# A graph kernel on eight cores: x in a ring of rows, list sums beside the adj stream, own adj columns transposed inside the pair search

**Trace summary.** The page is one execution under the profiler, slowest core; times in us unless marked ns, Lnnn a source line. Parts: engine busy times, 40 slices in busy tenths (PEclk is TensorE's granted clock), DMA queues, the critical chain, the costliest instruction groups (busy, mean ns, idle before and its releaser), DMA issues.

```text
span 264.0 us, 2925 instructions; the slowest of 8 cores (256.5 to 264.0 us)
## 1 busy us (share of the span) xinstructions
PE 141.3 (54%) x990; PEld 82.8 (31%) x990; DVE 159.3 (60%) x416; ACT 106.2 (40%) x170; POOL 100.2 (38%) x74
## 2 busy tenths in 40 slices
PE   0000123343354097835000469859896999999930
PEld 0000101122232033203000267337665875444400
DVE  4079675964455767999300896797656793275060
ACT  1419987766668940400000000855435522042110
POOL 5970000300000182288883188888888300000000
PEclk9999999999999999965555555999998899999995
DMA  8854999999999999363577089987674400000002
GB/s 221 259 181 130 278 300 294 314 293 315 336 321 349 318 342 255 64 98 50 109 216 149 19 191 314 203 117 115 103 117 85 73 24 0 0 2 0 5 1 86
DMA packets 13874, 43.89 MB, mean 166 GB/s; under 512 B 3673, under 2 KB 3673, under 8 KB 11069
## 3 DMA queue, kind: packets, MB, share of 16 engines
q1 hardware_dynamic: 6400, 26.22, 32.1%
q0 software_dynamic: 7104, 17.24, 30.0%
q10 hardware_dynamic: 348, 0.17, 0.3%
HBM read 52.07 MB, written 0.52 MB: 199 GB/s over the span
## 4 chain that ended last, share of the span: by engine, by line
PE 28%; DMA 26%; ACT 13%; DVE 11%; issue 9%; POOL 5%; SPq 4%; ACTq 0%; POOLq 0%; DVEq 0%
DMA v<-in_x 12%; PE bank L606 10%; DMA stage<-in_adj 6%; ACT a L808 5%; DMA roll_t<-in_roll 5%; PE bank L590 4%; DMA e_pair<-in_pairs,e_pid 4%; PE bank L573 4%; POOL v L450 3%; PE bank L613 3%; PE bank L705 3%; SPq L372 2%; ACT own L830 2%; DVE nbr_u L1022 2%; SPq L379 1%
## 5 line engine op out<-in xcount | busy, mean ns | idle before, releaser
L450 POOL DMA_INDIRECT v<-in_x,nbr_u x32 | 53.8, 1680 | 17.9 <-DMA v<-in_x,nbr_u 9.5
L1022 DVE FIND_INDEX8 nbr_u<-eights,stage 128x8 uint32<-128x2056 f32 x16 | 36.7, 2294 | 0.0
L531 PE MATMUL bank<-ones_h,a 128*128 128x1 f16 x224 | 8.2, 166 | 45.2 <-ACT a L808 45.2
L606 PE MATMUL bank<-v,w_all 128*128 128x512 f32 x64 | 28.6, 592 | 0.0
L808 ACT ACTIVATE a<-stage 128x2048 fp8e4<-128x2048 f32 x14 | 26.8, 1911 | 2.1 <-DMA stage<-in_adj 2.1
L531 PEld LDWEIGHTS bank<-ones_h,a 128*128 128x128 fp8e4 x224 | 7.1, 105 | 50.2 <-ACT a L808 50.1
L573 PE MATMUL bank<-gbuf,spread 128*128 128x512 f32 x32 | 20.7, 734 | 2.6 <-DVE v L1122 2.0
L469 POOL DMA_INDIRECT gbuf<-in_x,rest_i x16 | 17.9, 1116 | 7.9 <-PE bank L573 4.4
L903 ACT ACTIVATE e_sm<-e_sm 128x1 f32<-128x1 f32 x1 | 0.2, 203 | 49.5 <-DVE e_sm L1252 49.5
L590 PE MATMUL bank<-r_list,s_list 128*128 128x128 f16 x256 | 19.8, 228 | 0.0
L1021 DVE TENSOR_TENSOR stage<-stage,off_diag 128x128 f32<-128x128 f32 x16 | 4.6, 289 | 23.5 <-ACT a L808 23.5
(11 more groups left out here) (305 smaller groups left out, 308.7 us busy)
## 6 DMA issues: line engine op xcount, KB each, us to landing
stage<-in_adj SPq DMA_DIRECT2D x16, 1024.0 KB, 9.4
v<-in_x SPq DMA_DIRECT2D x8, 512.0 KB, 13.2
own_t<-in_adj SPq DMA_DIRECT2D x2, 1024.0 KB, 16.6
stage<-in_wq_t SPq DMA_DIRECT2D x1, 1024.0 KB
stage<-in_wk_t SPq DMA_DIRECT2D x1, 1024.0 KB
v<-in_x,nbr_u POOLq DMA_INDIRECT x32
out_dram<-x_own SPq DMA_DIRECT2D x2, 256.0 KB, 2.9
gbuf<-in_x,rest_i POOLq DMA_INDIRECT x16
```

The source lines that it names most:

```text
L450: pool.indirect_dma_start(v32[:, t, :], None, x_pad, bass.IndirectOffsetOnAxis(ap=u32(nbr_u[:, t, s:s + 1]), axis=0), bounds_check=N - 1, ...
L531: last = pe.matmul(bank[:, 4, j:j + 1], tile[:, blk(j)], ones_h[:, 0:1], start=(J == 0 and j == 0), stop=(J == NT - 1), skip_group_check=True)
L606: last = pe.matmul(bank[:, b, :], w_all[:, t, blk(b)], v32[:, t, :], start=(t == 0), stop=(t == NT - 1))
L1022: dve.max_index(nbr_u[:, J, :], eights[:, 0, :], stage[:, J % NS, :]).then_inc(found, 1)
```

**Timings so far.**

| what | value |
|---|---|
| time, three runs | 269.14 us median (264.09 to 274.76) |
| the profiled execution's own time | 265.82 us |
| its span (slowest core; cores 256.5 to 264.0) | 264.0 us |
| PE busy | 141.3 us, 54% |
| DVE (VectorE) busy | 159.3 us, 60% |
| ACT (ScalarE) busy | 106.2 us, 40% |
| POOL (GpSimd) busy | 100.2 us, 38% |
| DMA | 43.89 MB, 166 GB/s over the span |
| chain that ended last, by engine | PE 28%, DMA 26%, ACT 13%, DVE 11%, issue 9% |

**Task.**

```python
def L0(x, adj, pairs, Wq, bq, Wk, bk):           # 2048 rows of 512, 10000 pairs, 8 heads
    sub, obj = pairs[:, 0], pairs[:, 1]
    q = (x[sub] @ Wq.T + bq).reshape(-1, 8, 64)
    k = (x[obj] @ Wk.T + bk).reshape(-1, 8, 64)
    att = ((q * k).sum(-1) / np.sqrt(64)).T
    scores = jnp.zeros((8, n, n)).at[:, sub, obj].set(att)
    scores = jnp.where((1.0 - adj).astype(bool)[None], -jnp.inf, scores)
    scores = scores.at[:, di, di].set(1e-07)     # the diagonal
    return jax.nn.softmax(scores, axis=2).sum(axis=0) / 8 @ x

def L1(x, C, A):
    a = (A + A.T) * 0.5 + eye
    dinv = a.sum(1) ** -0.5
    return C @ (dinv[:, None] * a * dinv[None, :]) @ x
x = layernorm(x + L0(x, adj, ...))
x = layernorm(x + L1(x, adj, adj))
```

**Change tried.** x no longer lies in v32 to be scaled and added to in place. It comes through a ring of six row tiles (`xr`), ScalarE writes the scaled rows straight into PSUM, and the matmul of the rest rows adds to them there; the two direct gathers go to v32, the first as a plain gather into cleared memory, the second with an add. The own adj columns (`own_t`) are loaded after the fourth adj tile, into the half of v32 that is not yet in use. Six list sums stand between the steps of `find`, two between the steps of `match`; the transposes of the own columns move from the stream into `match`. The rest lists are made in three batches instead of two. The diagonal and roll come in one small transfer, and the pairs in one padded transfer, at the head of SyncE's queue.

```diff
-ADD_GAP = 3
+ADD_GAP = 2
-        NG = 6
+        NG = 7
-        own_t = sb("own_t", [P, OT, N], F32)
+        NX = 6
+        xr = sb("xr", [P, NX, D], F32)
+        own_t = v32[:, NT // 2:NT, :].rearrange("p t d -> p (t d)").rearrange("p (b n) -> p b n", b=OT)
-        lists = {S0: lbuf[:, 0, :], S0 + 1: lbuf[:, 1, :], S1: flat[:, 0:2 * N], S1 + 1: flat[:, 2 * N:4 * N],
+        lists = {S0: lbuf[:, 0, :], S0 + 1: lbuf[:, 1, :], S1: lbuf[:, 0, :], S1 + 1: lbuf[:, 1, :],
-        BATCHES = ((0, 8), (8, 16))
+        BATCHES = ((0, 2), (2, 9), (9, 16))
-        LIST_ORDER = (S0, S0 + 1, S1, S1 + 1, 0, 1, RS, RS + 1)
+        LIST_ORDER = (0, 1, S0, S0 + 1, S1, S1 + 1, RS, RS + 1)
+        SUM_AT = {4: 0, 5: 1, 7: S0, 8: S0 + 1, 11: S1, 12: S1 + 1}
...
         # SyncE
             def load_x(c):
-                sp.dma_start(v32[:, 2 * c:2 * c + 2, :], x_tiles[:, 2 * c:2 * c + 2, :]).then_inc(x_in[c], 16)
-
+                if 2 * c >= NX:
+                    sp.wait_ge(scaled, 2 * c + 2 - NX)
+                at = 2 * c % NX
+                sp.dma_start(xr[:, at:at + 2, :], x_tiles[:, 2 * c:2 * c + 2, :]).then_inc(x_in[c], 16)
+
+            sp.dma_start(facts_t[:], facts).then_inc(facts_in, 16)
+            sp.dma_start(pair_i[0:64], pairs_2.rearrange("q (n c) -> q n c", c=2)).then_inc(pairs_in, 16)
             for J in range(NT):
                 load_tile(J)
-            for c in range(4):
+                if J == 3:
+                    for b in range(OT):
+                        sp.dma_start(own_t[:, b, :], adj2[blk(b), 1, :]).then_inc(l_in[b], 16)
+            for c in range(NX // 2):
                 load_x(c)
-            for b in range(OT):
-                sp.dma_start(own_t[:, b, :], adj2[blk(b), 1, :]).then_inc(l_in[b], 16)
-            for c in range(4, NT // 2):
-                load_x(c)
-            sp.wait_ge(summed, LIST_ORDER.index(S1 + 1) + 1)
+            sp.wait_ge(cast, NT)
+            sp.wait_ge(found, NT)
...
         # GpSimd
             def add_first(t):
-                pool.wait_ge(scaled, t + 1)
+                if t == NT // 2:
+                    pool.wait_ge(cleared, 6)
                 pool.wait_ge(found, t + 1)
-            pool.wait_ge(cast, NT // 2)
             gather_list(S0)
             gather_list(S0 + 1)
+            for h in range(2):
+                pool.memset(v32[:, 4 * h:4 * h + 4, :], 0.0).then_inc(cleared, 1)
+            pool.wait_ge(summed, OT)
+            pool.memset(v32[:, NT // 2:NT, :], 0.0).then_inc(cleared, 1)
             gather_list(S1)
             gather_list(S1 + 1)
-            pool.wait_ge(cleared, 2)
-            for t in range(6):
-                gather_x(t)
             gather_list(RS)
             gather_list(RS + 1)
-            gather_x(6)
+            pool.wait_ge(cleared, 5)
+            for t in range(9):
+                gather_x(t)
             pool.wait_ge(pid_set, 1)
             (the gather of e_pair)
-            gather_x(7)
+            gather_x(9)
+            gather_x(10)
             pool.wait_ge(idx_set, 1)
-            pool.wait_ge(summed, LIST_ORDER.index(S1 + 1) + 1)
...
         # TensorE
             def row_sums(t):
                 pe.wait_ge(rest_in[t % NG], 16 * (t // NG + 1))
                 pe.wait_ge(spread_set, t + 1)
-                if t == 0:
-                    pe.wait_ge(rest_idx, NB_)
-                if t >= 2:
-                    pe.wait_ge(v_set, t - 1)
-                pe.matmul(bank[:, 2 + t % 2, :], spread[:, t % 4, :], gbuf[:, t % NG, :], start=True, stop=True).then_inc(s_mm, 1)
+                pe.wait_ge(scaled, t + 1)
+                pe.matmul(bank[:, 2 + t % 2, :], spread[:, t % 4, :], gbuf[:, t % NG, :], start=False, stop=True,
+                          skip_group_check=True).then_inc(s_mm, 1)
...
             for q in range(QP):
                 match(q)
+                if 2 <= q < 2 + NT // 2:
+                    own_columns(q - 2)
...
             row_sums(3)
-            project_edges()
             own_weights(0)
             own_weights(1)
+            project_edges()
+            own_weights(2)
             row_sums(4)
             (the products of the scores)
-            own_weights(2)
+            own_weights(3)
             row_sums(5)
-            own_weights(3)
             row_sums(6)
...
         # ScalarE
             def scale_x(t):
                 if t % 2 == 0:
                     act.wait_ge(x_in[t // 2], 16)
+                if t == 0:
+                    act.wait_ge(primed, 1)
+                if t >= 2:
+                    act.wait_ge(v_set, t - 1)
                 act.wait_ge(coef_set, batch_of[t] + 1)
-                act.activation(v32[:, t, :], v32[:, t, :], ACT.Copy, scale=row(RATIO)[:, t:t + 1]).then_inc(scaled, 1)
+                act.activation(bank[:, 2 + t % 2, :], xr[:, t % NX, :], ACT.Copy, scale=row(RATIO)[:, t:t + 1]).then_inc(scaled, 1)
...
         # VectorE, in the loop of find
+                if I in SUM_AT:
+                    list_sum(SUM_AT[I])
...
             for q in range(QP):
                 match(q)
+                if q == 3:
+                    list_sum(RS)
...
+                if q == 7:
+                    list_sum(RS + 1)
...
+                if q == 16:
+                    list_weights()
             live_counts()
-            list_sum(S0)
+            row_scales()
             live_places()
-            list_sum(S0 + 1)
+            add_rows(0)
             live_ids()
             edge_maps()
-            add_rows(0)
-            list_sum(S1)
+            add_rows(1)
             edge_rows()
-            list_sum(S1 + 1)
-            add_rows(1)
+            add_rows(2)
             edge_masks()
-            row_scales()
-            list_sum(0)
             edge_neighbours()
-            list_sum(1)
-            list_sum(RS)
-            list_sum(RS + 1)
-            list_weights()
-            add_rows(2)
+            add_rows(3)
+            add_rows(4)
             edge_scores()
-            add_rows(3)
+            add_rows(5)
             edge_max()
-            add_rows(4)
+            add_rows(6)
```

More of the change, by code:

```diff
@@ L32, with gnn_residual_kernel @@
 LIVE_MAX = 32
-ADD_GAP = 3
-def gnn_residual_kernel(nc, x_pad, adj2, diag, pairs, wq_t, wk_t, bq, bk, roll, out):
+ADD_GAP = 2
+def gnn_residual_kernel(nc, x_pad, adj2, facts, pairs, pairs_2, wq_t, wk_t, bq, bk, out):
     N, D = adj2.shape[0], x_pad.shape[1]
@@ L114, in gnn_residual_kernel @@
         hi_f = sb("hi_f", [P, P], F32)
-        roll_t = sb("roll_t", [P, 1], F32)
         unroll = sb("unroll", [P, 1], F32)
-        diag_t = sb("diag_t", [P, NT], F32)
+        facts_t = sb("facts_t", [P, NT + 1], F32)
         row_sum = sb("row_sum", [P, NT], F32)
@@ L224, in gnn_residual_kernel @@
         pairs_in = sem("pairs_in")
-        roll_in = sem("roll_in")
-        diag_in = sem("diag_in")
+        facts_in = sem("facts_in")
+        primed = sem("primed")
         w_in = sem("w_in")
@@ L352, in gnn_residual_kernel @@
         q_t = gbuf[:, 4, :].rearrange("p (c i) -> p c i", c=DC)
-        gen_bias = own_t[:, 0, D:3 * D].rearrange("p (a d) -> p a d", a=2)
+        gen_bias = xr[:, 0:2, :]
         gen_pair = gbuf[:, 5, 0:2 * GC].rearrange("p (k c) -> p k c", c=2)
         gen_pair_i = gbuf[:, 5, 2 * GC:4 * GC].bitcast(I32).rearrange("p (k c) -> p k c", c=2)
-        gen_wrap = own_t[:, 1, 0:GC]
+        gen_wrap = xr[:, 2, 0:GC]
         gen_row_hot = w_all[:].rearrange("p t i -> p (t i)").bitcast(BF16)[:, 0:P]
@@ L359, in gnn_residual_kernel @@
         gen_sum = stage[:, 0, 0:N]
-        gen_r = own_t[:, 1, D:D + OWN]
+        gen_r = xr[:, 3, 0:OWN]
         block = ctx.enter_context(nc.Block())
@@ L386, in _ @@
                 sp.dma_start(bias[:, n, :], b.rearrange("(a d) -> a d", a=1).broadcast_to((P, D))).then_inc(b_in, 16)
+            for c in range(NX // 2, NT // 2):
+                load_x(c)
             sp.wait_ge(bad_set, 1)
@@ L438, in gather_list @@
                 if k < S1:
[L439 to L442, removed]
+                    pool.wait_ge(cleared, 2 + b)
                 else:
-                    pool.wait_ge(summed, LIST_ORDER.index(S0 + b) + 1)
+                    pool.wait_ge(summed, LIST_ORDER.index(k - OT) + 1)
                 pool.indirect_dma_start(lists[k], None, adj_both,
@@ L447, in gather_list, with add_first @@
                                         bounds_check=N - 1, oob_is_err=False).then_inc(l_in[k if k < RS else k - S1], 16)
-            def add_slot(t, s, done):
+            def add_first(t):
+                if t == NT // 2:
+                    pool.wait_ge(cleared, 6)
+                pool.wait_ge(found, t + 1)
                 pool.indirect_dma_start(v32[:, t, :], None, x_pad,
-                                        bass.IndirectOffsetOnAxis(ap=u32(nbr_u[:, t, s:s + 1]), axis=0),
-                                        bounds_check=N - 1, oob_is_err=False, compute_op=ALU.add).then_inc(done[t % 4], 16)
```

(131 more changed lines are left out.)

11 lines of the change are left out of this document (1 added, 10 removed).

**Estimate beforehand.** It took DMA to bound the adj stream, GpSimd's late e_pair the wait after the pair search, and PE the tail; -13 - 11.5 + 6 + 4.6 + 5 = about -9 us, 8 counted: 265.8 - 8 = 258 us, range 247 to 270.

**Effect.** The kernel now needs 11.9% more time.

The changed kernel takes 297.07 us (median of 4 runs, 294.28 to 298.31) against 266.62 us (median of 4, 263.88 to 274.76). Runs in which the cores of one die took longer at a lower clock are left out wherever runs are compared; the others are called undisturbed. Over the undisturbed runs the ratio is 1.119, 95% interval 1.100 to 1.138: 12% slower. The profiled execution of after took 296.58 us with a span of 294.8 us; before had 265.82 and 264.0.

The account below looks back on a forecast made before the run.

Parts of the forecast that it names:

- Row adds put earlier into the edge chain cost about 5 us: In the edge chain, calling the additions of row sums to rows earlier was to add about 5 us.
- The PE-bound tail keeps its length: TensorE, busy for all of 205 to 240 us, was to keep its tail's length; 8 of about 9 us gained were counted.
- The way to the other side: Row sums tied to ScalarE's in-order queue, plus a stream ending 10 us later: about 274 us; slower had chance 0.16.
- Its first part: In the tail, each of the last 12 rows was to cost 1 to 1.5 us more through ScalarE's queue.
- Of the 17.97 us about 13 go.: After the pair search, VectorE's 17.97 us wait for e_pair was to shrink by about 13 us, GpSimd arriving on time.
- 6 were forecast: The stream's last search of a tile, at 87.9 us, was to come about 6 us later, net of the early gain.
- two list sums for it, 4.6 us: Two list sums moved into the pair search were to lengthen it by 4.6 us.
- "11.5 us" for five list sums ahead of the scores: Five of eight moved list sums stood ahead of the edge scores outside the e_pair wait; removing them was to save 11.5 us.
- the earlier start: Roll first in the sync queue, instead of at 14.9 us after 9.81 us idle, was to gain the stream 6 us.

**Why the prediction was wrong.**

**The main cause of the measured 12%.** The order in which the calls stand on VectorE and ScalarE. VectorE's additions of row sums to the rows (`add_rows`) stood one place ahead of the edge steps, before TensorE had made their row sums, and ScalarE's scalings of x stood behind the copies of the own weights (`save_w`) and the norm outputs; so VectorE, TensorE and ScalarE waited for each other in turn. Four edge steps on VectorE (scores, maximum, weights, norms) started 30.0 us late, all together, behind the products that they read, where they had started 9.5 us late before; VectorE waited 65.4 us for row sums in all, where it had waited 11.3. With the same instructions and six row adds and seven scalings called elsewhere, the kernel took 263.9 us against 294.3, with before at 260.4 to 263.6 on the same chip. This kernel is called the repaired order below. With the row adds alone moved it took 283.1 us; with the scaling of x left out, a term of the result with it, 281.3; with the row adds moved and the scaling left out, 261.7.

**The step that failed: "Row adds put earlier into the edge chain cost about 5 us", with nothing in the sum for ScalarE's scalings.** The stretch from the reading of the edge neighbours to the first product of own_y (the last big product, which makes the output rows) grew from 48.4 to 77.2 us, by 28.8, and moving the row adds and the scalings together gave back 30 us. An addition takes 0.7 us, but what counts is how late it makes the calls behind it. Row sums are TensorE's products that a row add waits for. Row add 4 stood for 22.84 us before its row sum was there; the edge scores behind it began 5.5 us after the projection, their input, was done. With the maximum, the weights and the norms that is 30.0 us.

**"The PE-bound tail keeps its length".** This was taken from TensorE's full busy time from 205 to 240 us. Most of the loss lies ahead of that stretch, but own_y itself also grew, from 43.1 to 47.2 us. In the repaired order it takes 43.1 again. TensorE was limiting only as long as each of its products was handed over in time; the diff changes that timing in two engines' lists of calls.

**The way to the other side** that was named, row sums hanging on ScalarE's in-order queue, was one of the two causes: leaving the scaling out gave 13 us. Its first part, 12 to 18 us, was near that. Its time, 274 us with a stream that ends 10 us later (it ended 5.0 later), was 20 us short of the fastest run, as the row adds came on top. The Trainium skill, PSUM — Partial Sum Buffer, section Engine vs sequencer instructions, says that the queues of ScalarE, VectorE and GpSimd are strict FIFO and that matmuls complete in program order. The traces agree: the scaling of row 8 started at 226.24 us, directly after norm outputs that nothing on TensorE was waiting for, and moved ahead of them it freed the row sum of its 5.7 us wait.

**"Of the 17.97 us about 13 go."** This is VectorE's wait for e_pair, the pairs found, which GpSimd gathers. It went whole, as GpSimd got there in time. But e_pair was read only 3.8 us earlier, as the pair search ended 17.4 us later: 5.0 from the end of the stream (6 were forecast) and 12.4 from the search itself, which took 36.4 us from the last find's end instead of 24.0. The forecast had counted two list sums for it, 4.6 us. Core 3 is the extreme: on the seven other cores the search took 31.4 to 35.6 us, where before had 23.6 to 24.2, so 4.6 us was too little there too. Beside the list sums, the step that turns the sums into weights now stands in it (VectorE's chain from 126.8 to 129.6 us), and VectorE waits longer for the products of the search, 7.2 us in three waits on core 3 where before had 2.9 in two (the longest, 5.5 us, was at most 2.0 us on the seven other cores). What of this comes from the own columns' transposes was not run alone.

**"11.5 us" for five list sums ahead of the scores.** They were taken away, but brought almost nothing. From the reading of e_pair to the first own_y before took 64.1 us, and the repaired order, without these sums there, 63.3. The part from the edge neighbours on takes 46.5 us (48.4 before), since TensorE is busy for 41 of them in both. Work of an engine was priced as if it stood alone on the path, though the window of that part in before showed the limit: 41.4 of its 49 us were TensorE's.

**The clock.** Of the longer stretch, 8.6 us are TensorE's own: it was busy for 50.0 us instead of 41.4 with the same matmuls, at a granted clock of 0.78 of full speed on average instead of 0.92. Its two levels, 1.2 and 2.4 GHz, show in single rows: a row sum's pair of products took 2.05 us after TensorE had stood idle for 5.7 us, and 1.08 us right behind other products. The Trainium skill, TensorE: Matmul & The Clock Gate, section What's actually happening, says that the throttled state is the default and activity releases it; the trace agrees with that in these two rows. The slower clock is a consequence of the waits: in the repaired order the granted clock is 0.92 again.

**What to carry to other kernels.**

When a diff moves calls on several engines that hand one another small results, write the lists of two engines side by side and ask of each call whether what it waits for has been issued before the next thing that its partner needs. A call placed one step too early costs the time by which it makes the calls behind it late, not its duration, and not all of its wait: here a 0.7 us addition held an engine for 22.8 us and made the next step 5.5 us late, and four such steps came to 30.0 us. And before judging a restructuring by its time, try its calls in another order: the same instructions gave 294 and 264 us.

**What the runs showed of the hardware.**

VectorE's small operations were stretched while GpSimd filled a buffer. The two instructions that took 0.41 and 0.40 us in the kernel before took 3.26 and 3.80 us in after, where they coincide with long memsets; DVE's timeline in after:

```profile
8.52 3.26 DVE L1040 TENSOR_SCALAR w_all<-w_all 52x500 int32<-52x500 int32 x1
11.71 3.80 DVE L1041 TENSOR_SCALAR w_all<-w_all 52x500 int32<-52x500 int32 x1
```

and GpSimd's, in the same kernel:

```profile
8.01 3.50 POOL L497 MEMSET gbuf<- 128x3584 f32 x1
11.46 7.50 POOL L499 MEMSET lbuf<- 128x4096 f32 x2
```

The first ends at 11.78 us, just after the memset of gbuf (11.51). In before it was the first of these four conversions that was held: its 52x1000 elements took 3.45 us beside the memsets of lbuf and ended at 18.55, after them (18.02), and the next instruction of that size took 0.67 us. Together the four took 4.9 us in before and 9.7 in after. The copy of two elements that list_valid makes took 1.06 us and ended at 54.48 us, as the memset of v32 did (50.95 + 3.51 = 54.46). FIND_INDEX8 (51.21 us in after) kept its 2.29 us beside that memset. Why some are held and others not was not tested. It took part of what the earlier start was to bring: the first find began at 15.8 us instead of 20.3, though what VectorE waits for ahead of it, roll and the pairs, had landed 9 us sooner (in use at 5.8 us instead of 14.9).
